# Performer prologue: folded query weights in PSUM banks of their own, the key loop's credits given at once, a DMA semaphore for the folded query weight

## The chip, the cores and the metric

The kernel runs on one core of one Trainium2 chip. The metric is device time in microseconds (us), the median of several runs; before the change it is 660.89 us. The work of a core is spread over engines that run their own instruction streams and wait for each other by semaphores: TensorE (PE, matmuls; PEld is its weight load), VectorE (DVE), ScalarE (ACT), GpSimd (POOL) and SyncE (SP), which here issues the DMA transfers.

## The reference

Six stages follow each other, each with its layer norm ahead and a residual sum behind: Performer attention, a cross attention, a mixture of experts, four spectral layers, a second cross attention, a routed expert layer. The change lies in the first stage alone. x is 8 x 128 tokens of 128 features, 16 heads of 64, 64 random features:

```
x = x + _L0_attn_ref(_layernorm(x), ...)
q = einsum('bnd,dhk->bnhk', x, Wq);  k, v likewise with Wk, Wv
data_dash = einsum('bnhd,md->bnhm', data * dn, proj)
diag = sum(square(data)) * (dn * dn) / 2
mx = max over m for the queries, one max over everything for the keys
features = ratio * (exp(data_dash - diag - mx) + 1e-6)
kv = einsum('bnhm,bnhd->bhmd', kf, v);  num = qf . kv;  den = qf . sum(kf)
attn = num / den, then Wo, layer norm, an ELU network, layer norm
```

## The kernel before

Data are float32 and tokens lie in 8 batches of 128. `stage_performer` has a prologue and a key loop; `performer_queries` follows with the query loop.

**Prologue.** DVE and POOL make the layer norm, PE turns the 8 normed batches into banks 6 and 7 of PSUM (L271), and ACT copies them out as xT (L309). The projection `proj` is folded into the key and the query weights: 8 products of wkT with proj2 (L280) fill PSUM banks 0 and 1, ACT copies them out, scaled, as wdk (L312); then 8 products of wqT fill **the same** banks 0 and 1, and ACT copies those out as wdq. So the second product waits for the first copy (`wde` >= 1), and also for both transfers that count on `in_wq` (wqT and wq, 32). Behind it PE waits for the second copy (`wde` >= 2), since the key loop's first matmul writes banks 0 and 1 again, and only then gives three credits, each an instruction of PE's sequencer.

**Key loop.** For each batch PE multiplies a copy of xT (xTp, two slots, copied by POOL, L219) with wk into banks 0 and 1, with wdk into banks 2 and 3, and with wv into banks 4 and 5 (L295; two products of 512 columns each, and a float32 product shows as two matmul records). ACT squares the first pair (L318), DVE sums the squares, takes the maximum and subtracts (L248 to L253), ACT copies the values (L321). Credits stand for free buffers: `v_in` lets POOL write xTp, `sq_ok` frees banks 0 and 1, `dk_ok` banks 2 and 3, `v_ok` banks 4 and 5. Loops are hardware loops of two batches a turn.

**Behind it** the query loop begins with x times wq (L491); a global maximum of the keys goes PE to DVE to PE to DVE to ACT to POOL before the first key feature is used.

SP issues all transfers of the stage ahead of it, in the order of its code.

Of the kernel before, what the change touches and what calls it, by code (L numbers as in the profile page):

```python
# [13 lines left out]
P = 128  # L14
# [111 lines left out]
def stage_performer(nc, S, A):  # L126
    with ExitStack() as ctx:
        def sb(name, shape, dt=F32):
# [23 lines left out]
        ones = S.ones  # L152

        in_x, in_id, in_row = sem("in_x"), sem("in_ident"), sem("in_rows")
        in_wk, in_wdk, in_wv, in_wq, in_wo, in_ffn = (sem(n) for n in (
            "in_wk", "in_wdk", "in_wv", "in_wq", "in_wo", "in_ffn"))

        with ExitStack() as c2:
            wqT = c2.enter_context(nc.sbuf_tensor("p_wqT", [P, NPAIR, D], F32))
# [5 lines left out]
                "a_dk_used", "a_pool"))  # L165
            m1, m2, m3, m4, m5 = (sem(n) for n in ("a_max1", "a_maxT", "a_max2", "a_maxbc", "a_max3"))
            kept = dict(wq=wq, wdq=wdq, wo=wo, xTp=xTp, vaug=vaug, ddk=ddk, sq=sq, diag=diag, nkmax=nkmax, epsk=epsk,
                        w1=w1, w2=w2, b1=b1, rows=rows, in_wo=in_wo, in_ffn=in_ffn, in_row=in_row, v_in=v_in, sq_ok=sq_ok, dk_ok=dk_ok, red_ok=red_ok,
                        consts=pchain, negated=m5)
            queries_pool, queries_act, queries_dve, queries_pe = performer_queries(nc, S, c2, kept)  # L170
            block = c2.enter_context(nc.Block())
# [1 line left out]
            @block.sync  # L173
            def _(sp):
                load(sp, xres[:], A["x"], in_x)
                load(sp, ident[:], A["ident"], in_id)
                load(sp, wkT[:], A["pwkT"], in_wdk)
                sp.wait_ge(cst, 1)
                load(sp, proj2[0:PD, 0:PM], A["projT"], in_wdk)
                load(sp, proj2[PD:P, PM:P], A["projT"], in_wdk)  # L180
                load(sp, wk[:], A["pwk"], in_wk)
                load(sp, wv[:], A["pwv"], in_wv)
                load(sp, wqT[:], A["pwqT"], in_wq)
                load(sp, wq[:], A["pwq"], in_wq)
                load(sp, wo[:], A["pwo"], in_wo)
                load(sp, w1[:], A["pw1"], in_ffn)
                load(sp, w2[:], A["pw2"], in_ffn)
                load(sp, b1[:], A["pb1"], in_ffn)
                load(sp, S.ctxT[:], A["ctxT"], S.in_x0)
                for i, n in enumerate("qkvo"):  # L190
                    load(sp, S.x0w[:, i], A["x0w" + n], S.in_x0)
                load(sp, S.headmask[:], A["headmask"], S.in_x0)
                load(sp, S.x0cols[:, 0:1], A["x0bq"], S.in_x0)
                load(sp, S.x0cols[:, 1:2], A["x0bk"], S.in_x0)
                load(sp, S.x0rows[:, 0], A["x0bv"].partition_broadcast(P), S.in_x0)
                load(sp, S.x0rows[:, 1], A["x0bo"].partition_broadcast(P), S.in_x0)
                for i, n in enumerate(("pln1g", "pln1b", "pln2g", "pln2b", "pb2")):
                    load(sp, rows[:, i, :], A[n].partition_broadcast(P), in_row)
# [23 lines left out]
            @block.vector  # L222
            def _(dve):
                dve.wait_ge(in_x, 16)
                for h in range(2):
                    for i in range(HB):
                        dve.bn_stats(stats[:, h, i], xres[:, HB * h + i]).then_inc(dstat, 1)
                    dve.wait_ge(dstat, HB * (h + 1))
                    for i in range(HB):
                        m = dve.bn_aggr(mv[:, h, i], stats[:, h, i])  # L230
                    m.then_inc(dmv, 1)
                for h in range(2):
                    dve.wait_ge(dmv, h + 1)
                    dve.wait_ge(rstd, h + 1)
                    for i in range(HB):
                        b = HB * h + i
                        m = dve.tensor_scalar(xhat[:, b], xres[:, b], mv[:, h, i, 0:1], S.rstd[:, h, i:i + 1],
                                              ALU.subtract, ALU.mult)
                    m.then_inc(hat, 1)

                dve.sem_inc(red_ok, 2)
                dve.sem_inc(dk_ok, 1)
                with dve.Fori(0, NB // 2) as i:
                    b = i * 2
                    for j in range(2):
                        dve.wait_ge(sq_ok, b + (j + 2))
                        dve.wait_ge(dk_ok, b + (j + 1))
                        dve.tensor_reduce(diag[:, j], sq[:, j].rearrange("p (h d) -> p h d", h=PH), AX.X, ALU.add  # L248
                                          ).then_inc(red_ok, 1)
                        dve.wait_ge(dk_in, b + (j + 1))  # L250
                        dve.tensor_reduce(kmax[:, bass.ds(b + j, 1)], psum[:, 2:4, :].rearrange("p a n -> p (a n)"), AX.X, ALU.max)
                        dve.wait_ge(red_ok, b + (j + 3))
                        dve.tensor_tensor(ddk[:, bass.ds(b + j, 1), :].rearrange("p o (h m) -> p (o h) m", h=PH),  # L253
                                          psum[:, 2:4, :].rearrange("p a (h m) -> p (a h) m", m=PM),
                                          diag[:, j, :, None].broadcast_to([P, PH, PM]),
                                          ALU.subtract).then_inc(dk_ok, 1)
                dve.wait_ge(dk_ok, NB + 1)
                dve.tensor_reduce(kmax1[:], kmax[:], AX.X, ALU.max).then_inc(m1, 1)
                dve.wait_ge(m2, 1)
                dve.tensor_reduce(kmaxn[:], psum[0:1, 6, 0:P], AX.X, ALU.max).then_inc(m3, 1)  # L260
                dve.wait_ge(m4, 1)
                dve.tensor_scalar(nkmax[:], psum[:, 7, 0:1], -1.0, None, ALU.mult).then_inc(m5, 1)
                queries_dve(dve)

            @block.tensor
            def _(pe):
                pe.wait_ge(in_id, 16)
                for h in range(2):
                    pe.wait_ge(hat, h + 1)
                    for i in range(HB):  # L270
                        m = pe.transpose(psum[:, 6 + h, i * P:(i + 1) * P], xhat[:, HB * h + i], ident[:])  # L271
                    m.then_inc(tp, 1)

                pe.wait_ge(in_wdk, 48)
                for n, w in enumerate((wkT, wqT)):
                    if n:
                        pe.wait_ge(in_wq, 32)
                        pe.wait_ge(wde, 1)
                    for q in range(NPAIR):
                        m = pe.matmul(psum[:, q // 4, (q % 4) * P:(q % 4 + 1) * P], w[:, q], proj2[:], start=True, stop=True)  # L280
                    m.then_inc(wdp, 1)
                pe.wait_ge(in_wk, 16)
                pe.wait_ge(in_wv, 16)
                pe.wait_ge(wde, 2)
                pe.sem_inc(v_in, 2)
                pe.sem_inc(sq_ok, 1)
                pe.sem_inc(v_ok, 1)
                with pe.Fori(0, NB // 2) as i:
                    b = i * 2
                    for j in range(2):  # L290
                        pe.wait_ge(xtp, b + (j + 1))
                        for (w, bank, done, used) in ((wk, 0, k_in, sq_ok), (wdk, 2, dk_in, dk_ok), (wv, 4, v_in, v_ok)):
                            pe.wait_ge(used, b + (j + 1))
                            for n in range(2):
                                m = pe.matmul(psum[:, bank + n, :], xTp[:, j], w[:, n * 512:(n + 1) * 512], start=True, stop=True)  # L295
                            m.then_inc(done, 1)
                queries_pe(pe, 0)
                pe.wait_ge(m1, 1)
                pe.transpose(psum[0:1, 6, 0:P], kmax1[:], ident[:]).then_inc(m2, 1)
                queries_pe(pe, 1)  # L300
                pe.wait_ge(m3, 1)
                pe.matmul(psum[:, 7, 0:1], ones[0:1, :], kmaxn[:], start=True, stop=True).then_inc(m4, 1)
                queries_pe(pe, 2)

            @block.scalar
            def _(act):
# [2 lines left out]
                    act.activation(xT[:, h * HALF:(h + 1) * HALF], psum[:, 6 + h], ACT.Copy).then_inc(xTr, 1)  # L309
                for n, w in enumerate((wdk, wdq)):  # L310
                    act.wait_ge(wdp, n + 1)
                    act.activation(w[:], psum[:, 0:2].rearrange("p a n -> p (a n)"), ACT.Copy, scale=DN).then_inc(wde, 1)  # L312
                with act.Fori(0, NB // 2) as i:
                    b = i * 2
                    for j in range(2):
# [11 lines left out]
def performer_queries(nc, S, ctx, L):  # L327
# [156 lines left out]
    def queries_pe(pe, part):  # L484
# [9 lines left out]
        def begin(part):  # L494
            if part == 0:
                pe.sem_inc(qfte, QF0)
                pe.sem_inc(atte, AT0)
                pe.sem_inc(nrm, NR0)
                pe.sem_inc(xo, XO0)
                pe.wait_ge(L["sq_ok"], NB + 1)  # L500
            else:
                pe.wait_ge(L["dk_ok"], NB + 1)
                pe.wait_ge(L["in_wo"], 16)
            project(0, 0, (part,))
# [1635 lines left out]
```

## Time and profile before

| | |
|---|---|
| median of 3 runs | 660.89 us (660.86 to 662.22) |
| the profiled execution | 661.13 us, its span 659.4 us |
| mean granted TensorE clock | 0.936 |
| busy: PE, DVE, ACT, POOL | 569.2, 459.9, 330.9, 82.7 us |
| DMA | 15.49 MB, 23 GB/s over the span |

The span runs from the first to the last instruction; the 1.73 us by which the execution's own time is longer lie around it. A busy PE is not a PE at its peak: at the granted clock 0.5 (1.2 GHz) the same matmul is busy about twice as long as at 1.0 (2.4 GHz).

### The profile page before, as it was taken

The numbers are of one execution on the slowest core, as the hardware profiler recorded it, in microseconds if no ns is written. First come the engines' busy times: TensorE is split into PE (matmuls) and PEld (weight loads), VectorE is DVE, ScalarE is ACT, GpSimd is POOL, SyncE is SP. The second block draws the span as 40 slices with busy tenths as digits, with TensorE's granted clock in tenths as the row PEclk, the third lists the DMA queues.
The fourth block names the chain that finished last, engine by engine and source line by source line (L and its number), as shares of the span: only waits on it lengthen the run. The fifth ranks groups of instructions, "written<-read, shape, count | busy, mean of one in ns | idle before, by whom it ended". The sixth has DMA issues, their size and how long they took to land. (4 is left out here: it accounts for less than half of the span.)

```text
span 659.4 us, 9085 instructions
## 1 busy us (share of the span) xinstructions
PE 569.2 (86%) x3201; PEld 332.0 (50%) x3201; DVE 459.9 (70%) x1004; ACT 330.9 (50%) x564; POOL 82.7 (13%) x96
## 2 busy tenths in 40 slices
PE   4899699999967997899997569999999999988675
PEld 3344377786643555456665223554545545445434
DVE  2466646686655774644455789999999999972864
ACT  2343345454446774322221365776786767834640
POOL 2000221210152220100000200102101111001010
PEclk9899789999959999899999599999999999998858
DMA  8100000000030000410100500000000000000000
GB/s 314 23 0 0 1 1 1 2 1 1 1 96 1 1 2 2 161 33 18 31 16 6 183 0 0 1 1 0 0 1 0 1 0 1 0 0 2 1 0 33
DMA packets 11001, 15.49 MB, mean 23 GB/s; under 512 B 2769, under 2 KB 7761, under 8 KB 10705
## 3 DMA queue, kind: packets, MB, share of 16 engines
q1 hardware_dynamic: 10960, 14.97, 7.1%
q8 instruction: 24, 0.39, 0.2%
q14 instruction: 17, 0.13, 0.1%
HBM read 14.44 MB, written 0.52 MB: 23 GB/s over the span
## 5 line engine op out<-in xcount | busy, mean ns | idle before, releaser
L1620 PE MATMUL psum<-l_xnT,l_wqkv 128*128 128x512 f32 x96 | 51.6, 635 | 8.9 <-issue 7.0
L1431 DVE TENSOR_TENSOR l_r<-l_r,l_t 128x1024 f32<-128x1024 f32 x48 | 57.2, 1219 | 0.1
L1431 DVE TENSOR_TENSOR l_t<-l_q 128x1024 f32<-128x1024 f32 (+1 forms) x32 | 55.4, 1752 | 0.0
L1338 POOL TENSOR_TENSOR rstd<-rstd,nhalf 128x4 f32<-128x4 f32 x16 | 24.5, 1532 | 202.3 <-DVE rstd L1375 202.3
L1103 ACT ACTIVATE m_sg<-psum 128x512 f32<-128x512 f32 x32 | 19.0, 597 | 56.8 <-PE psum L1201 56.7
L1509 ACT ACTIVATE l_q<-psum,l_cols 128x512 f32<-128x512 f32 x48 | 32.7, 682 | 26.8 <-PE psum L1620 26.8
L1137 DVE TENSOR_TENSOR m_fT<-m_sg,psum 128x512 f32<-128x512 f32 x32 | 21.9, 688 | 31.0 <-ACT m_sg L1103 30.9
L1200 PE MATMUL psum<-xT,m_wg 128*128 128x512 f32 x64 | 33.1, 598 | 1.5 <-DVE m_fT L1137 1.5
L1209 PEld LDWEIGHTS psum<-m_wd,m_fT 128*128 128x128 f32 x256 | 30.8, 192 | 6.7 <-issue 6.7
L1201 PE MATMUL psum<-xT,m_wu 128*128 128x512 f32 x64 | 32.7, 592 | 0.0
L1620 PEld LDWEIGHTS psum<-l_xnT,l_wqkv 128*128 128x128 f32 x96 | 17.2, 198 | 30.0 <-issue 30.0
L1669 PEld LDWEIGHTS psum<-l_wm,l_g 128*128 128x128 f32 x256 | 29.8, 192 | 3.8 <-issue 3.8
L874 DVE TENSOR_REDUCE x_min<-psum 128x4 f32<-128x512 f32 x32 | 21.9, 688 | 14.0 <-PE psum L993 13.3
L1209 PE MATMUL psum<-m_wd,m_fT 128*128 (+1 forms) x256 | 30.8, 275 | 0.0
L1660 PE MATMUL psum<-l_xnT,l_wf 128*128 128x512 f32 x64 | 29.8, 609 | 0.9
L1669 PE MATMUL psum<-l_wm,l_g 128*128 128x128 f32 x256 | 29.9, 275 | 0.0
L1524 ACT ACTIVATE l_q<-psum,l_cols 128x512 f32<-128x512 f32 x24 | 16.5, 687 | 23.4 <-PE psum L1625 23.4
L1625 PE MATMUL psum<-l_q,l_minus_turn 128*128 128x512 f32 x48 | 25.7, 617 | 2.8 <-ACT l_q L1519 2.8
L248 DVE TENSOR_REDUCE p_diag<-p_sq 128x16 f32<-128x1024 f32 x8 | 9.8, 1220 | 25.3 <-ACT p_sq L318 25.3
L1144 DVE SCALAR_TENSOR_TENSOR xres<-psum,m_r,xres 128x128 f32<-128x128 f32 x64 | 18.0, 345 | 10.1 <-PE psum L1209 10.1
L359 POOL TENSOR_TENSOR p_kf<-p_kf,p_epsk 128x1024 f32<-128x1024 f32 x8 | 15.1, 1893 | 66.7 <-ACT p_kf L368 66.7
L1631 PE MATMUL psum<-l_r,l_hneg 128*128 128x512 f32 x48 | 22.4, 596 | 1.0 <-DVE l_r L1431 1.0
(265 smaller groups left out, 1253.0 us busy)
## 6 DMA issues: line engine op xcount, KB each, us to landing
l_wqkv<-in_lwqkv_dram SPq DMA_DIRECT2D x4, 384.0 KB, 5.1
m_wg<-in_mwg_dram SPq DMA_DIRECT2D x8, 128.0 KB, 2.3
m_wu<-in_mwu_dram SPq DMA_DIRECT2D x8, 128.0 KB, 2.4
m_wd<-in_mwd_dram SPq DMA_DIRECT2D x1, 1024.0 KB, 6.0
l_wf<-in_lwf_dram SPq DMA_DIRECT2D x4, 256.0 KB, 5.4
l_wm<-in_lwm_dram SPq DMA_DIRECT2D x1, 1024.0 KB, 8.3
xres<-in_x_dram SPq DMA_DIRECT2D x1, 512.0 KB, 3.5
p_wkT<-in_pwkT_dram SPq DMA_DIRECT2D x1, 512.0 KB, 4.0
```

The costliest lines, as they stand in the source:

```text
L874: dve.tensor_reduce(mn[:, j, h], s, AX.X, ALU.min).then_inc(mnr, 1)
L1200: pe.matmul(psum[:, h], wg[:, j, fb * P:(fb + 1) * P], xT[:, h * HALF:(h + 1) * HALF], start=True, stop=True)
L1201: pe.matmul(psum[:, 2 + h], wu[:, j, fb * P:(fb + 1) * P], xT[:, h * HALF:(h + 1) * HALF], start=True, stop=True).then_inc(gu, 1)
L1209: m = pe.matmul(psum[:, 4 + 2 * j + h, q * P:(q + 1) * P], fT[:, j, 2 * fb + h, q * P:(q + 1) * P], wd[:, one(e * MFB + fb), :].rearrange( ...
L1338: pool.tensor_tensor(S.rstd[:, h], S.rstd[:, h], S.nhalf[:, 0:HB], ALU.pow).then_inc(N.rstd, 1)
L1431: dve.tensor_tensor(out, x, y, op).then_inc(ham, 1)
L1509: act.activation(Q[:, h, 2 * (c_ % 2), KQV[c_ // 2]], psum[:, Q_BANK[n]], ACT.Identity, bias=cols[:, l, LQB + c_:LQB + c_ + 1]).then_inc(q ...
L1620: pe.matmul(psum[:, Q_BANK[n]], wqkv[:, l, ORDER[n]], xnT[:, h], start=True, stop=True).then_inc(q_in, 1)
L1625: pe.matmul(psum[:, Q_BANK[X_AT[n]]], turn_[:], Q[:, u % 2, 3, KQV[n]], start=False, stop=True, skip_group_check=True).then_inc(red, 1)
L1631: m = pe.matmul(psum[:, 7], (hneg if k else hart)[:], R[:, u % 2, k], start=(k == 0), stop=(k == 3))
L1660: pe.matmul(psum[:, 4 + f % 3], wf[:, l, f * P:(f + 1) * P], xnT[:, h], start=True, stop=True).then_inc(h_in, 1)
L1669: m = pe.matmul(psum[:, 7, k * P:(k + 1) * P], gT[:, h, f, k * P:(k + 1) * P], wm[:, l * LFB + f], start=False, stop=(f == LFB - 1 and k = ...
```

## The change

The two folds get banks of their own (wkT's banks 0 and 1, wqT's banks 2 and 3), so the second product waits for no copy. wqT's transfer counts on a semaphore of its own, `in_wdq`; the wait for wq goes to the first product of the query loop. PE gives its three credits at the very start of its stream instead of behind the second copy, and waits ahead of the key loop for the first copy only (`wde` >= 1). The credit for banks 2 and 3, which DVE gave at once, is now given behind a wait for the second copy (`wde` >= 2).

```diff
             @block.sync
-                load(sp, wqT[:], A["pwqT"], in_wq)
+                load(sp, wqT[:], A["pwqT"], in_wdq)
                 load(sp, wq[:], A["pwq"], in_wq)
...
             @block.vector
                 dve.sem_inc(red_ok, 2)
+                dve.wait_ge(wde, 2)
                 dve.sem_inc(dk_ok, 1)
                 with dve.Fori(0, NB // 2) as i:
...
             @block.tensor
+                pe.sem_inc(v_in, 2)
+                pe.sem_inc(sq_ok, 1)
+                pe.sem_inc(v_ok, 1)
                 pe.wait_ge(in_id, 16)
...
                 for n, w in enumerate((wkT, wqT)):
                     if n:
-                        pe.wait_ge(in_wq, 32)
-                        pe.wait_ge(wde, 1)
+                        pe.wait_ge(in_wdq, 16)
                     for q in range(NPAIR):
-                        m = pe.matmul(psum[:, q // 4, (q % 4) * P:(q % 4 + 1) * P], w[:, q], proj2[:], start=True, stop=True)
+                        m = pe.matmul(psum[:, 2 * n + q // 4, (q % 4) * P:(q % 4 + 1) * P], w[:, q], proj2[:], start=True, stop=True)
                     m.then_inc(wdp, 1)
                 pe.wait_ge(in_wk, 16)
                 pe.wait_ge(in_wv, 16)
-                pe.wait_ge(wde, 2)
-                pe.sem_inc(v_in, 2)
-                pe.sem_inc(sq_ok, 1)
-                pe.sem_inc(v_ok, 1)
+                pe.wait_ge(wde, 1)
                 with pe.Fori(0, NB // 2) as i:
...
             @block.scalar
                     act.wait_ge(wdp, n + 1)
-                    act.activation(w[:], psum[:, 0:2].rearrange("p a n -> p (a n)"), ACT.Copy, scale=DN).then_inc(wde, 1)
+                    act.activation(w[:], psum[:, 2 * n:2 * n + 2].rearrange("p a n -> p (a n)"), ACT.Copy, scale=DN).then_inc(wde, 1)
...
                 pe.wait_ge(L["sq_ok"], NB + 1)
+                pe.wait_ge(L["in_wq"], 16)
```

No engine's instructions change places except PE's three credits, which the listing of the order leaves out; what changes is what stands in the waits. On PE, from the turns to the first product of the key loop, before (a_hat: normed batches; a_wd: copies of folded weights; a_sq, a_xTp, a_dk_used, a_v: the credits):

```order
L271 MATMUL psum<-ident,xhat 128x128 [waits a_hat]
L280 MATMUL psum<-p_proj,p_wkT 128x128 [waits in_wdk]
L280 MATMUL psum<-p_proj,p_wqT 128x128 [waits a_wd,in_wq]
L288 UNCONDITIONAL_BRANCH [waits a_wd,in_wk,in_wv]
L295 MATMUL psum<-p_wk,p_xTp 128x512 [waits a_sq,a_xTp]
L295 MATMUL psum<-p_wdk,p_xTp 128x512 [waits a_dk_used]
```

and the same rows now:

```order
L275 MATMUL psum<-ident,xhat 128x128 [waits a_hat]
L283 MATMUL psum<-p_proj,p_wkT 128x128 [waits in_wdk]
L283 MATMUL psum<-p_proj,p_wqT 128x128 [waits in_wdq]
L288 UNCONDITIONAL_BRANCH [waits a_wd,in_wv,in_wk]
L295 MATMUL psum<-p_wk,p_xTp 128x512 [waits a_sq,a_xTp]
L295 MATMUL psum<-p_wdk,p_xTp 128x512 [waits a_dk_used]
```

The wqT product has lost a_wd; the loop's entry (the branch) waits for a_wd still, but for the first copy, no longer for the second. On DVE, at the entry of its key loop, the difference is

```order
-L243 UNCONDITIONAL_BRANCH
-L243 ISA
-L247 REGISTER_ALU [waits a_sq]
-L248 TENSOR_REDUCE p_diag<-p_sq 128x16 [waits a_dk_used]
-L251 ISA [waits a_dk_psum]
+L244 UNCONDITIONAL_BRANCH [waits a_wd]
+L244 ISA
+L248 REGISTER_ALU [waits a_sq]
+L249 TENSOR_REDUCE p_diag<-p_sq 128x16 [waits a_dk_used]
+L252 ISA [waits a_dk_psum]
```

where one wait, for the second copy, has come ahead of the loop.

## Rows read from the trace of the kernel before

**Rows 1.** The page: span, then the granted clock in 40 slices.

```profile
span 659.4 us, 9085 instructions
PEclk9899789999959999899999599999999999998858
```

**Rows 2.** Timeline of PE: start, duration, line, tile; in brackets idle before.

```profile
10.64 2.73 PE L280 MATMUL psum<-p_proj,p_wkT 128*128 128x128 f32 x16
14.58 2.02 PE L280 MATMUL psum<-p_proj,p_wqT 128*128 128x128 f32 x16 [1.21 <-ACT p_wdk L312]
18.57 3.23 PE L295 MATMUL psum<-p_wk,p_xTp 128*128 128x512 f32 x4 [1.97 <-POOL p_xTp L219]
21.60 2.34 PE L295 MATMUL psum<-p_wdk,p_xTp 128*128 128x512 f32 x4
25.49 1.88 PE L295 MATMUL psum<-p_wk,p_xTp 128*128 128x512 f32 x4
27.21 1.88 PE L295 MATMUL psum<-p_wdk,p_xTp 128*128 128x512 f32 x4
30.64 1.88 PE L295 MATMUL psum<-p_wk,p_xTp 128*128 128x512 f32 x4
35.79 1.88 PE L295 MATMUL psum<-p_wk,p_xTp 128*128 128x512 f32 x4
61.54 1.88 PE L491 MATMUL psum<-p_wq,xT 128*128 128x512 f32 x4
```

**Rows 3.** Timeline of ACT, from the copies of xT to the folded weights.

```profile
10.89 0.60 ACT L309 ACTIVATE xT<-psum 128x512 f32<-128x512 f32 x1 [0.69 <-PE psum L271]
13.41 1.02 ACT L312 ACTIVATE p_wdk<-psum 128x1024 f32<-128x1024 f32 x1 [1.93 <-PE psum L280]
16.64 1.02 ACT L312 ACTIVATE p_wdq<-psum 128x1024 f32<-128x1024 f32 x1 [2.20 <-PE psum L280]
```

**Rows 4.** Timeline of POOL: the first two copies of xT.

```profile
18.03 0.53 POOL L219 COPY p_xTp<-xT 128x128 f32 x2 [9.58 <-PEq L285]
```

**Rows 5.** Stretches: busy time (and count) by engine, granted clock, DMA share, GB/s.

```profile
core 0: us, PE busy (x) PEld busy (x) DVE busy (x) ACT busy (x) POOL busy (x), PEclk, DMA share, GB/s
16.60:18.57 1.97, 0.00 (x1) 0.03 (x1) 0.00 (x0) 1.02 (x1) 0.53 (x2) 1.00 0.92 141
18.00:19.00 1.00, 0.43 (x1) 0.30 (x2) 0.00 (x0) 0.00 (x0) 0.53 (x2) 1.00 0.13 8
19.00:20.00 1.00, 1.00 (x3) 0.41 (x2) 0.00 (x0) 0.00 (x0) 0.00 (x0) 0.55 0.53 39
18.57:25.49 6.92, 6.92 (x12) 2.94 (x13) 2.49 (x3) 1.02 (x1) 0.00 (x0) 0.75 0.11 10
30.64:61.54 30.90, 30.90 (x73) 13.66 (x72) 20.89 (x19) 12.29 (x12) 1.74 (x6) 1.00 0.00 0
```

**Rows 6.** SP's timeline: issues of three weights.

```profile
3.97 0.43 SPq L39 DMA_DIRECT2D p_wv<-in_pwv_dram  x1
4.44 0.43 SPq L39 DMA_DIRECT2D p_wqT<-in_pwqT_dram  x1
4.92 0.45 SPq L39 DMA_DIRECT2D p_wq<-in_pwq_dram  x1
```

**Rows 7.** DMA, 0.5 to 70 us: all packets, its queues, issues with us to landing.

```profile
DMA packets 3904, 5.55 MB, mean 80 GB/s; under 512 B 1088, under 2 KB 2624, under 8 KB 3904
q1 hardware_dynamic: 3904, 5.55, 25.0%
p_wv<-in_pwv_dram SPq DMA_DIRECT2D x1, 512.0 KB, 5.8
p_wqT<-in_pwqT_dram SPq DMA_DIRECT2D x1, 512.0 KB, 6.6
p_wq<-in_pwq_dram SPq DMA_DIRECT2D x1, 512.0 KB, 7.4
```

**Rows 8.** Waits over the span: who waited for whom, us, times, longest.

```profile
DVE stats L227 <- DMA xres<-in_x_dram: 4.3, 1, 4.3
```

**Rows 9.** Stretches behind the key loop, columns as in Rows 5.

```profile
65.56:68.96 3.40, 0.00 (x0) 0.00 (x0) 3.24 (x4) 1.15 (x1) 1.89 (x1) 1.00 0.00 0
71.49:77.13 5.64, 5.64 (x7) 2.49 (x8) 0.80 (x1) 1.86 (x2) 1.89 (x1) 0.50 0.01 3
83.95:87.37 3.42, 3.42 (x8) 1.86 (x7) 1.56 (x4) 0.00 (x0) 1.33 (x1) 0.50 0.00 0
```

More of the change, by code:

```diff
@@ L154, in stage_performer @@
         in_x, in_id, in_row = sem("in_x"), sem("in_ident"), sem("in_rows")
-        in_wk, in_wdk, in_wv, in_wq, in_wo, in_ffn = (sem(n) for n in (
-            "in_wk", "in_wdk", "in_wv", "in_wq", "in_wo", "in_ffn"))
+        in_wk, in_wdk, in_wv, in_wdq, in_wq, in_wo, in_ffn = (sem(n) for n in (
+            "in_wk", "in_wdk", "in_wv", "in_wdq", "in_wq", "in_wo", "in_ffn"))
         with ExitStack() as c2:
@@ L167, in stage_performer @@
             kept = dict(wq=wq, wdq=wdq, wo=wo, xTp=xTp, vaug=vaug, ddk=ddk, sq=sq, diag=diag, nkmax=nkmax, epsk=epsk,
-                        w1=w1, w2=w2, b1=b1, rows=rows, in_wo=in_wo, in_ffn=in_ffn, in_row=in_row, v_in=v_in, sq_ok=sq_ok, dk_ok=dk_ok, red_ok=red_ok,
+                        w1=w1, w2=w2, b1=b1, rows=rows, in_wq=in_wq, in_wo=in_wo, in_ffn=in_ffn, in_row=in_row, v_in=v_in, sq_ok=sq_ok, dk_ok=dk_ok, red_ok=red_ok,
                         consts=pchain, negated=m5)
```

## The prediction

> **What bounds the kernel now.** I read the page first, then the timelines of PE, ACT and POOL over the first 66 us, then tables of stretches with the granted clock, and last the transfers and waits. The change touches only what happens ahead of the key loop, so the question is whether that stretch sets the end.
>
> In PE's timeline [rows 2] the wkT product ends by the model at 10.64 + 2.73 = 13.37 us. PE then waits 1.21 us for ACT, which copies banks 0 and 1 from 13.41 for 1.02 us [rows 3], before the wqT product starts at 14.58. That one ends at 16.60, ACT copies from 16.64 to 17.66 [rows 3], POOL then writes xTp from 18.03, after 9.58 us of idleness that PE's sequencer ended [rows 4], and the key loop starts at 18.57 [rows 2]. From 16.60 to 18.57 PE does nothing [rows 5]. So a chain of PE, ACT, PE, ACT, PE's credits and POOL stands ahead of the loop, and PE is idle in both of its links of ACT.
>
> In the loop PE is the bound: from 30.64 to 61.54 it is busy 30.90 of 30.90 us, while DVE has 20.89 and ACT 12.29 [rows 5]. A batch there takes 30.64 - 25.49 = 5.15 us, and the next the same (35.79 - 30.64) [rows 2]. The first batch took 25.49 - 18.57 = 6.92 us, at a mean granted clock of 0.75 [rows 2, 5]. The clock was 1.00 from 18 to 19 us and 0.55 from 19 to 20 [rows 5]: it fell to its lower level (1.2 GHz) just after PE's idle 1.97 us, with the new matmuls already running. That idle time thus shows twice in the trace, as itself and as 6.92 - 5.15 = 1.77 us of slower matmuls.
>
> Behind the loop nothing is tied to an absolute time that could absorb an earlier end: over the whole span the list of waits has one wait of a computing engine for a transfer, DVE's 4.3 us for x at the start [rows 8]. The query loop's first product follows the key loop without a gap (61.54 [rows 2]). What the key loop ends earlier, the kernel should end earlier.
>
> **The change, part by part.**
>
> *Own banks for the folded query weights.* The wqT product no longer waits for the first copy. How soon can it follow wkT? Modelled ends overlap the next start when matmuls run back to back: 25.49 + 1.88 = 27.37, but the next group starts at 27.21 [rows 2], so 0.16 is tail. wqT starts at 13.37 - 0.16 = 13.21 instead of 14.58. Its own duration stays, 2.02 less the tail, 1.86; a matmul behind it can start at 13.21 + 1.86 = 15.07.
>
> *The transfer.* wqT is issued at 4.44 and lands 6.6 us later, at 11.0 [rows 6, 7], 2.2 us before it is needed. Before, PE also waited for wq, at 4.92 + 7.4 = 12.3 [rows 6, 7], which was below 14.58 as well. So the semaphore of its own takes away no wait that the trace shows: 0. Without it the wait for wq would still have passed by 12.3, under 13.21. The new wait for wq at 61.54 less the gain is 44 us late: 0. Values and keys: wv lands at 3.97 + 5.8 = 9.8 [rows 6, 7]; 0.
>
> *The loop's entry.* It waits for the first copy, done at 13.41 + 1.02 = 14.43 [rows 3], under 15.07 by 0.64. The banks 0 and 1 are then free.
>
> *Credits at once.* POOL needs v_in and xT. xT is whole at 10.89 + 0.60 = 11.49 [rows 3], so POOL can copy its two slots from about 11.5 for 0.53 us [rows 4], under wkT's product. Before, the way from the second copy's end to the first key matmul took 18.57 - 17.66 = 0.91 us: three credits, POOL's copy and the jump into the loop. Of these only the jump remains, and it is PE's sequencer's, which runs ahead of its matmuls: the jump back every two batches leaves no mark, the batches across it (25.49 to 30.64) and inside a turn (30.64 to 35.79) both taking 5.15 [rows 2]. I take 0; the other end is the whole 0.91.
>
> *The credit of banks 2 and 3.* This is the one wait that is added on a path. wqT's results now lie there, so batch 0's wdk product must wait until ACT has copied them and DVE has passed the credit on. DVE waits with nothing behind it but the loop itself, whose first work comes after the first squares. wqT ends at 15.07 + 0.16 = 15.23; ACT starts 0.04 later (as 13.37 to 13.41 [rows 2, 3]) and needs 1.02: 16.29. The way ACT, another sequencer, a third engine took 17.66 to 18.03 = 0.37 before, with three credits in it [rows 3, 4]; at most that here, so the credit is there by 16.66. The wdk product follows wk after 27.21 - 25.49 = 1.72, at 16.79 [rows 2]. It is in time by 0.13 us. Price 0; were the hops slower by 0.3, it would cost about 0.2.
>
> *Start of the loop.* 15.07 instead of 18.57: 3.50 us.
>
> *The clock.* PE now works without a break from 10.64 through wkT, wqT and the first batch; the idle 1.21 and 1.97 us are gone, and the trace shows no fall where PE was busy throughout (30.64 to 61.54 at 1.00 [rows 5]). So I let the first batch run at full pace, 5.15 instead of 6.92: 1.77 us more.
>
> The sum is 3.50 + 1.77 = 5.27 us. Against the profiled execution's 661.13 this gives 655.86; that execution lies 0.24 above the median of 660.89, so the forecast on the median is 660.89 - 5.27 = **655.6 us**.
>
> *What the shift does behind the key loop.* Later stretches also run at the lower level, each behind a stretch in which PE was idle: 71.49 to 77.13 behind the 3.40 us from 65.56 to 68.96, and 83.95 to 87.37 [rows 9]; the page's clock row has more near the middle and the end [rows 1]. Where exactly the clock turns need not move along with the program, so one of these may become longer or shorter. I price that by the one measured case, 1.77 us either way: 653.8 to 657.4 about the forecast.
>
> **The rivals.**
>
> *B. Only the waits come back, not the clock.* The fall at 19 us may hang on more than the two idle stretches, or the median's executions may not have had it in batch 0. For it: the clock was still 1.00 up to 19 us and fell when PE had already been at work since 18.57, so the turn is not tied tightly to the idle time. Against it: the stretch of lower clock is adjacent to the idle time and to nothing else. Gain 3.50, 657.4 us. The Trainium skill (TensorE: Matmul & The Clock Gate, Part 1) says that the point at which the clock turns is not tied to the kernel's start and differs from run to run; by that rule some executions of the kernel before would lack the fall, and the comparison would return 657.4 for them. One profile can't show that; the three runs, which lie within 1.4 us, allow it.
>
> *C. A later wait takes the gain.* The candidates are banks 2 and 3 (the credit through DVE) and the loop's entry. Both at their upper ends, 0.2 + 0.91, leave 4.16: 656.7, which lies inside the first case. To eat all of 5.27, the credit would have to be visible only about 5 us late, and ACT, which makes the copy, has only the first copy to do between 11.49 and then. No change would also come if the key loop didn't set the end, with some later stage waiting for a transfer; the single wait for a transfer [rows 8] speaks against it. 660.9 us.
>
> *D. Slower: code of the loop must be fetched.* The jump into the key loop comes now in the middle of the weight transfers, and there is no longer a wait of PE that would cover a fetch. Were the loop's code not on the chip, the fetch would queue with the weights, as wq did, 7.4 us [rows 7]. From 13.21 on, that puts the loop's start at 20.6, 2.0 behind 18.57, and the clock falls as before: 662.9 us. It decides from a fetch of 5.4 us on (18.57 - 13.21). Against it: between 0.5 and 70 us all 3904 packets are of the one data queue [rows 7], so no code was fetched there, and the same jump before took less than 0.91 us.
>
> **How the numbers follow.** The forecast's case (both terms, with a low stretch of the clock more or less behind) 0.66; B 0.21; C 0.08, half of it with a part of the gain left; D or a like loss 0.05. The range: the first case spans 653.8 to 657.4, and I take 653.7 as the low end. B has its middle at 657.4, and the same 1.77 spreads it, so I reach to 658.2, which takes in somewhat more than half of B. That leaves out about 0.07 of the first case's edges, 0.07 of B, and most of C and D, some 0.2 together. Runs of this kernel tell about 0.2% (1.3 us) from no change. Faster by more than that: the first case, B and half of C, 0.66 + 0.21 + 0.04 = 0.91. Within it: 0.05, slower: 0.04.
>
> **What would show it.** In the profile of the changed kernel: the wqT product starts right behind wkT's, near 13.2; POOL's first xTp copies near 11.5; the first L295 matmul near 15.1; batch 0's wdk product 1.7 us behind its wk product, not later; the second batch 5.15 us behind the first, with the granted clock 1.00 throughout to 61 us; the query loop's first product near 56.3. The sum fails if the granted clock falls between 15 and 25 us all the same (B), if PE's row names DVE or ACT as the releaser of the first wdk product with more than some tenths idle (C), if PE's sequencer is idle ahead of the first key matmul (D), or if the query loop starts 5 us earlier and the span is yet less than 4 us shorter (later stretches of lower clock).

## The result and the profile after

Over 12 executions each, the changed kernel takes 658.0 us in the median (656.3 to 664.7) against 661.82 of the kernel before; the ratio of the two kernels' times, with all executions in it, is 0.9966, with a 95% interval of 0.995 to 0.9982. By it the change makes the kernel faster by 0.34%, some 2.2 us, where 5.27 (0.8%) were forecast. The 12 times lie in two groups: eight at 656.3 to 658.4 and four at 661.7 to 664.7. The median of 658.0 lies in the lower group, 3.8 us under that of the kernel before; it is inside the forecast range of 653.7 to 658.2, 2.4 us above the forecast of 655.6.

The page of the profiled execution, 657.87 us, one of the lower group; columns as in [rows 1]:

```profile
span 656.1 us, 9084 instructions
PEclk9999799999969999999999599999999999998758
```

The span is 3.3 us shorter. The prologue does what was worked out; PE's timeline, with the rows that answer to [rows 2]:

```profile
10.84 2.71 PE L283 MATMUL psum<-p_proj,p_wkT 128*128 128x128 f32 x16
13.38 1.95 PE L283 MATMUL psum<-p_proj,p_wqT 128*128 128x128 f32 x16
15.17 1.88 PE L295 MATMUL psum<-p_wk,p_xTp 128*128 128x512 f32 x4
16.89 1.88 PE L295 MATMUL psum<-p_wdk,p_xTp 128*128 128x512 f32 x4
20.32 1.88 PE L295 MATMUL psum<-p_wk,p_xTp 128*128 128x512 f32 x4
56.38 1.88 PE L491 MATMUL psum<-p_wq,xT 128*128 128x512 f32 x4
```

No row has idle time ahead of it: wqT follows wkT at once, the key loop follows wqT, the wdk product comes 1.72 us behind wk, batch 2 comes 5.15 behind batch 1. POOL and ACT, answering to [rows 3, 4]:

```profile
11.95 0.53 POOL L219 COPY p_xTp<-xT 128x128 f32 x2 [3.29 <-ACT xT L309]
15.37 1.02 ACT L312 ACTIVATE p_wdq<-psum 128x1024 f32<-128x1024 f32 x1 [0.76 <-PE psum L283]
```

The stretches that answer to [rows 5], and one behind them:

```profile
15.17:20.32 5.15, 5.15 (x14) 2.28 (x13) 2.06 (x2) 2.05 (x2) 0.00 (x0) 1.00 0.89 133
20.32:56.38 36.06, 36.06 (x86) 15.94 (x85) 24.50 (x22) 14.34 (x14) 2.03 (x7) 1.00 0.00 0
77.28:84.10 6.82, 6.79 (x34) 5.01 (x35) 1.56 (x4) 1.13 (x2) 1.89 (x1) 0.50 0.00 0
```

The clock stays at 1.00 through the first batch and the whole key loop. The query loop's first product starts 61.54 - 56.38 = 5.16 us earlier, or 5.37 counted from PE's first turn (its first matmul, L275, which turns a normed batch), which this execution begins 0.21 later, at 8.68 instead of 8.47. But the last row is a low stretch of 6.8 us, where before 3.4 us stood [rows 9]. In it PE makes the first numerators (L530) and the next query product. After:

```profile
77.31 3.25 PE L530 MATMUL psum<-p_kvb,p_qfT 64*128 64x65 f32 x28 [2.74 <-DVE p_kv_last L434]
81.08 3.39 PE L491 MATMUL psum<-p_wq,xT 128*128 128x512 f32 x4
```

and the same pieces of work before:

```profile
82.21 1.78 PE L529 MATMUL psum<-p_kvb,p_qfT 64*128 64x65 f32 x28 [2.14 <-DVE p_kv_last L434]
84.51 3.30 PE L491 MATMUL psum<-p_wq,xT 128*128 128x512 f32 x4
```

The numerators took 1.78 us and take 3.25. The lead at the query product behind them is 84.51 - 81.08 = 3.43 us, and 3.3 at the end. In this execution the prologue and the first batch gained 5.4 us and the query loop gave 1.8 back.

### The profile page after: what moved, and what is told of

Same layout as the page of the kernel before. It is cut to its first block and busy times, and to the rows that moved or that the text cites. A ratio compares the mean times of both kernels' runs of the same rounds, so it can differ in the third digit from the quotient of the medians.

```text
span 656.1 us, 9084 instructions
## 1 busy us (share of the span) xinstructions
PE 568.4 (87%) x3201; PEld 333.0 (51%) x3201; DVE 459.9 (70%) x1004; ACT 330.9 (50%) x564; POOL 82.7 (13%) x96
```

## The experiments

Theory T: what is lost behind the prologue is lost in stretches of low clock, whose place and length depend on where the clock happens to turn, not on the change itself. U: the slower executions have a slower prologue. V: the query loop's loss is not the clock's. W: the loss at the experts only goes along.

**The changed kernel again, twice.** No edit.

> The changed kernel once more, for the spread of its times and a second trace. Theory T (the clock's later turns): batch 2 of the key loop again starts 5.2 us earlier than in the trace before; the loss lies behind it, in stretches of low clock behind PE's idle waits. The executions spread over 656 to 658.5 and near 662, and one near 662 would show 8 us or more of additional low clock somewhere behind 56 us. Rival U (the prologue): the slower executions have a cold clock in the prologue or the key loop, so that the key loop ends later in them.

> The changed kernel a third time, on the same chip as the run with one product at the router. Theory T: a third of the executions at 661.5 or above; in the trace, the lead over the trace before is 4.5 to 5.4 us at the query loop's first product in any case, and what is left at 95 us is near 3.5 if the second low stretch of the query loop is the longer one (6.8) and near 5 if it is the shorter one (3.4).

r1 gave 658.08 us (ratio 0.9964, 0.9935 to 0.9992), r2 657.48 (0.9952, 0.9925 to 0.9979). Five and four of 12 executions were at 661.5 us or above; with the first 12 that is 13 of 36. Both traces are of such executions (661.73 and 662.08 us). Their prologues are fast: the lead at the query loop's first product, counted from PE's first turn, is 5.05 and 4.86 us. U falls. The query loop takes 1.9 and 1.8 back, and another 3.0 goes at the first expert of the mixture of experts. The kernel before has longer executions too, but fewer: of its 81 executions timed here (beside the result and beside r1, m0 and r2), 74 lie at 659.8 to 663.1 us and 7 at 666.0 to 668.5. No trace was taken of one of the 7, so that they lose at the same places is not shown. PE's timeline there, in r1:

```profile
268.30 2.82 PE L1221 MATMUL psum<-m_router,xT 128*128 128x8 f32 x16 [0.78 <-ACT xT L122]
270.97 2.06 PE L1201 MATMUL psum<-xT,m_wg 128*128 128x512 f32 x2
272.82 1.91 PE L1202 MATMUL psum<-xT,m_wu 128*128 128x512 f32 x2
274.53 1.73 PE L1201 MATMUL psum<-xT,m_wg 128*128 128x512 f32 x2
```

and in the trace of the lower group:

```profile
267.94 1.92 PE L1221 MATMUL psum<-m_router,xT 128*128 128x8 f32 x16 [0.78 <-ACT xT L122]
269.72 1.10 PE L1201 MATMUL psum<-xT,m_wg 128*128 128x512 f32 x2
270.66 1.02 PE L1202 MATMUL psum<-xT,m_wu 128*128 128x512 f32 x2
271.52 1.02 PE L1201 MATMUL psum<-xT,m_wg 128*128 128x512 f32 x2
```

The same 6.7 us, in r1 and then in the lower group:

```profile
269.20:275.90 6.70, 6.70 (x16) 3.94 (x16) 2.86 (x12) 2.14 (x3) 0.00 (x0) 0.50 0.38 157
```

```profile
269.20:275.90 6.70, 6.28 (x19) 2.82 (x20) 4.91 (x19) 4.16 (x6) 0.00 (x0) 1.00 0.34 140
```

Same work, half the clock: the products of the first expert take 1.7 to 2.1 us instead of 1.0 to 1.1.

**Products added in the query loop's idle time,** to the kernel before (w1) and to the changed one (w2). Nothing reads them.

```diff
+def fill(pe, S, n):
+    for _ in range(n):
+        pe.matmul(S.psum[:, 6], S.ident[:], S.xT[:, 0:HALF], start=True, stop=True)
...
+            if n == 0:
+                fill(pe, S, 2)
             numerators(n, j, n + 2)
...
+        fill(pe, S, 3)
         keys_values(0, 0)
+        fill(pe, S, 1)
         pe.wait_ge(sqr, 1)
```

> The kernel before, with six products of 512 columns added that nobody reads (3 ahead of the first key features, 1 behind them, 2 ahead of the first numerators), in idle time of PE. Theory T: the low stretches of 71 to 77 and 84 to 87 us go, and with them 2.8 + 1.6 us at most; 657 to 659.5 us. Rival U says nothing of it beyond that the first batch stays at 6.9 us.

> The changed kernel with the same six products. Theory T: no low stretch between 13 and 170 us, the lead of 5.2 us over the kernel before with the same products is still 5.0 to 5.4 at 90 us of the trace, and what is then left of it at the end depends on the later turns (gain 3.4 to 6.8). Rival V (the loss in the query loop is not the clock's): the lead falls to 3.4 at 90 us as without the products.

w1 gave 660.46 us (0.9951, 0.9921 to 0.9982), w2 652.49 (0.9873, 0.9839 to 0.9907). From 60 to 100 us the clock stays up; w1, then w2:

```profile
60.00:100.00 40.00, 37.79 (x301) 23.35 (x300) 25.96 (x41) 17.05 (x17) 10.03 (x6) 1.00 0.01 1
```

```profile
60.00:100.00 40.00, 37.80 (x334) 25.23 (x333) 24.30 (x42) 17.81 (x18) 11.93 (x7) 1.00 0.01 1
```

and the first numerators start at 80.37 and 75.46 us:

```profile
80.37 1.78 PE L534 MATMUL psum<-p_kvb,p_qfT 64*128 64x65 f32 x28 [1.01 <-DVE p_kv_last L439]
```

```profile
75.46 1.78 PE L535 MATMUL psum<-p_kvb,p_qfT 64*128 64x65 f32 x28 [1.01 <-DVE p_kv_last L439]
```

The lead is 61.91 - 57.01 = 4.90 us at the query loop's first product and 80.37 - 75.46 = 4.91 here, so with the clock up the query loop takes nothing. V falls. (It is not quite the expected 5.2, since the clock rose later in w2's prologue.) The products gain 3.9 us in the query loop (32.85 to 28.95, in the table below), of the 4.4 at most that were expected. But w1's 660.46 misses the expected 657 to 659.5: in its trace, of an execution of 661.37, the gain is lost again at the first expert, as in r1. Three of its twelve executions, at 656.2 to 657.2, keep it. Two of w2's six executions are near 657; no trace shows where those two lose.

**A later start.** Two products ahead of the changed kernel's key loop.

```diff
                 pe.wait_ge(wde, 1)
+                pe.wait_ge(xTr, 2)
+                fill(pe, S, 2)
                 with pe.Fori(0, NB // 2) as i:
```

> The changed kernel with two products of 512 columns, which nobody reads, ahead of the key loop: PE stays busy and the loop starts 1.7 us later. Theory T: the lead at the key loop's end is 3.5 instead of 5.2, but the second low stretch of the query loop is then shorter, and the end moves by less than 0.9 us. Rival V: the end moves by the whole 1.7 us.

658.56 us (0.9944, 0.9915 to 0.9972), 0.5 above r1's 658.08, which ran with it on the same chip. The loop starts 16.95 - 15.17 = 1.8 us later than in the trace after:

```profile
15.24 1.88 PE L71 MATMUL psum<-xT,ident 128*128 128x512 f32 x4
16.95 1.88 PE L302 MATMUL psum<-p_wk,p_xTp 128*128 128x512 f32 x4
```

but the span is 656.4, 0.3 more. The second low stretch was the shorter one, as T has it; the first was longer than foreseen (10.2 us instead of 6.8). So 1.8 us of prologue are worth 0.3 us between these two traces. The times say somewhat more: one of d1's twelve executions lies above 661.5 and five of r1's, and the medians of the others are 658.1 and 657.2, 0.9 apart.

**Parts of the change in the kernel before.** Banks 2 and 3 for wqT alone (p1), the credits alone (p2), and neither, but products that keep PE busy in the two waits of the prologue (c1).

```diff
p1:  -                        pe.wait_ge(wde, 1)
     -  ... psum[:, q // 4, ...      +  ... psum[:, 2 * n + q // 4, ...
     -  ... psum[:, 0:2] ...         +  ... psum[:, 2 * n:2 * n + 2] ...
p2:  +                pe.sem_inc(v_in, 2); sq_ok, v_ok     # at the start of PE's stream
     -                pe.sem_inc(v_in, 2); sq_ok, v_ok     # ahead of the key loop
c1:  +                        pe.wait_ge(xTr, 2)
     +                        fill(pe, S, 1)
                              pe.wait_ge(wde, 1)
     +                fill(pe, S, 2)
                      pe.wait_ge(wde, 2)
```

> The kernel before with banks 2 and 3 for the wqT product alone; credits and waits for the second copy and for wq as before. The wqT product starts at 13.2 to 13.4 us, the second copy ends near 16.3, and the key loop starts 0.9 behind it, near 17.3: 1.3 of the 3.5 us. PE is idle for some 2 us still ahead of the loop; whether the first batch takes 5.15 or up to 6.9 us tells whether the one idle stretch is enough for the clock to fall.

> The kernel before with the three credits at the start of PE's stream alone. POOL's first copies move to 11.5 us; the way from the second copy's end (17.7) to the first key product shrinks from 0.9 to 0.1 to 0.5 us, so the key loop starts 0.4 to 0.8 us earlier; PE's first idle wait of 1.2 us stays.

> The kernel before with three products of 512 columns, which nobody reads, in the two idle waits of the prologue (one ahead of the wqT product, two ahead of the key loop), all waits as before. Theory T (the slow first batch is the clock's answer to the two waits): no low clock between 13 and 60 us, the key loop starts at 18.6 to 19.0, batch 2 follows 5.15 us behind it instead of 6.92. Rival (the first batch is slow for something else, as a first use of the banks or the weights): 6.9 us still.

p1, one execution, 658.39 us:

```profile
13.64 1.95 PE L279 MATMUL psum<-p_proj,p_wqT 128*128 128x128 f32 x16
17.56 1.96 PE L294 MATMUL psum<-p_wk,p_xTp 128*128 128x512 f32 x4 [1.97 <-POOL p_xTp L219]
22.79 1.88 PE L294 MATMUL psum<-p_wk,p_xTp 128*128 128x512 f32 x4
```

p2, one execution, 664.76 us:

```profile
18.35 1.96 PE L295 MATMUL psum<-p_wk,p_xTp 128*128 128x512 f32 x4 [1.52 <-ACT p_wdq L312]
23.58 1.88 PE L295 MATMUL psum<-p_wk,p_xTp 128*128 128x512 f32 x4
```

The banks move the loop's start by 18.57 - 17.56 = 1.0 us, or 1.2 counted from the first turn; the credits shorten PE's second wait from 1.97 to 1.52, by 0.45. In both, the first batch takes 5.2 us instead of 6.9: in one trace each, neither the second wait alone (p1) nor both with the second one shortened (p2) brought the clock down, while in w1, which has both in full and whose clock first rose at 12.85 us, between p2's 12.76 and p1's 12.96, it fell. The first wait alone was not run. p1 keeps its lead of 2.9 us to the end; p2's 1.9 us are taken by the query loop (1.8), and 3.0 more go at the experts, so that a shorter prologue ends in a longer execution.

c1 was 660.39 us over 10 executions (1.0002, 0.9981 to 1.0022):

```profile
17.35 1.88 PE L71 MATMUL psum<-xT,ident 128*128 128x512 f32 x4
19.40 1.96 PE L303 MATMUL psum<-p_wk,p_xTp 128*128 128x512 f32 x4 [0.17 <-POOL p_xTp L224]
24.63 1.88 PE L303 MATMUL psum<-p_wk,p_xTp 128*128 128x512 f32 x4
```

The first batch takes 5.23 us: its slowness was the clock's, not that of a first use of the banks. The loop starts at 19.40, 0.8 later than before and above the expected 18.6 to 19.0, as the clock first rose at 15.0 us in this execution and at 12.3 in the trace before; so here 1.7 is gained and 0.8 lost. Over ten executions, eight at 659.4 to 661.4 and two near 665.4, nothing measurable is left.

**The kernel before again.**

> The kernel before once more, for a second trace. Theory T: the key loop starts at 18.4 to 19.2 us; the point of the clock's turns may differ from the first trace, and with it the first batch (5.15 to 6.92 us); the end within 659 to 663 us.

660.95 us. Key loop at 18.57, batch 2 at 25.49, as in [rows 2]:

```profile
18.57 3.42 PE L295 MATMUL psum<-p_wk,p_xTp 128*128 128x512 f32 x4 [1.97 <-POOL p_xTp L219]
25.49 1.88 PE L295 MATMUL psum<-p_wk,p_xTp 128*128 128x512 f32 x4
```

**The query loop in all traces.** Eleven traces share the query loop's code, ten of them in the table and d1 below it; w1 and w2 have the added products. From its first product to the second batch's numerators, beside the place where the first low stretch begins (counted from the first product of the key features, L511 of the kernel before) and the length of the second low stretch:

| trace | low begins, us behind L511 | second low stretch, us | loop, us |
|---|---|---|---|
| after | -0.17 | 6.8 | 34.67 |
| r1 | 0.19 | 6.8 | 34.74 |
| p2 | 0.32 | 6.8 | 34.65 |
| r2 | 0.38 | 6.8 | 34.60 |
| m2 (below) | 0.53 | 6.8 | 34.48 |
| m0 (below) | 0.76 | 3.4 | 32.62 |
| r3 | 1.15 | 3.4 | 32.70 |
| p1 | 1.31 | 3.4 | 32.83 |
| before | 1.34 | 3.4 | 32.85 |
| c1 | 1.55 | 3.4 | 32.95 |
| w1, w2 | no low stretch | none | 28.95 |

The loss of 1.6 to 1.9 us against the trace before is there or not, and in the ten traces of the table the place of the turn separates the two without an exception; a faster prologue alone does not (p1 and m0 have one and lose nothing). Only d1, whose first stretch began 1.65 us ahead and was longer, lies between, at 33.44.

This place is tied to the clock's first rise, in the prologue. In after, r1, r2, m0, m2 and d1 the query loop's first low stretch begins 51.2 us behind that rise, in p1, p2 and c1 54.6, in before and r3 58.0. A late rise delays the work by about half as much as the stretch: in m0 the rise comes 1.74 us later than in after (14.16 and 12.42), the first product of the key features 0.79 later (64.59 and 63.80). Of the five traces of the changed kernel's query loop behind its own prologue, the four with the rise at 12.42 to 13.85 have the longer second stretch, m0 with the latest has the shorter. And where the rise comes at nearly the same time, at 12.28 before and 12.42 after, the first low stretch, before and then after,

```profile
70.30:77.13 6.83, 5.64 (x7) 2.52 (x8) 1.71 (x4) 3.05 (x3) 1.89 (x1) 0.50 0.01 2
```

```profile
63.62:70.45 6.83, 5.28 (x36) 3.31 (x37) 2.43 (x5) 2.10 (x2) 2.02 (x2) 0.50 0.01 2
```

begins 6.68 us earlier and the first product of the key features only 5.16 (68.96 and 63.80). Between these two traces the change moved the low stretch 1.5 us ahead of where it had lain in the work.

**One product ahead of the router of the experts,** in the changed kernel (m0, m2 the same again) and in w2's (m1).

```diff
                 pe.wait_ge(S.in_router, 32)
+                keep_warm(pe, S, 7, 1)
                 pe.wait_ge(N.xT, 2)
```

> The changed kernel with one product of 512 columns, which nobody reads, in PE's wait ahead of the router of the mixture of experts. Theory T (the slower executions lose 3 us at the first expert, where the clock falls a second time): no execution near 662 and above, all within 656 to 659.5, the median about 657.5. Rival W (the slower executions come from somewhere else, and the fall there only goes along): some 4 of 12 executions are near 662 still.

> The changed kernel with the one product ahead of the router once more, for more executions beside the six. Theory T: again none at 661.5 or above; the fastest group 656 to 658.5. Rival W: a third of them there.

> The changed kernel with the six products of the query loop and the one of the mixture of experts. Theory T: all executions at 651.5 to 653.5, none near 657 as two of six were without the one at the experts. Rival W: the same two groups, 652 and 657.

m0: 657.8 us (0.9949, 0.9936 to 0.9962), six executions of 656.2 to 658.5. m2: 656.8 (0.992, 0.9894 to 0.9946), twelve of 656.2 to 659.1. None of these 18 is at 661.5 or above, where 13 of 36 without the product are (4 of the 12 of r2, on m2's chip). W falls. In m2's trace the first expert runs at full clock:

```profile
269.20:275.90 6.70, 6.28 (x23) 3.12 (x22) 4.58 (x18) 4.02 (x5) 0.00 (x0) 1.00 0.41 171
```

From the cross attention's first product (L748 of the kernel before, `psum<-ctxT,x0w`) to the fifth expert's first one it takes 150.8 to 151.0 us in ten traces and 154.0 in four (r1, r2, p2, w1), all four with the additional low stretch. m0's trace also has the shorter second low stretch of the query loop:

```profile
77.67 2.06 PE L530 MATMUL psum<-p_kvb,p_qfT 64*128 64x65 f32 x28 [2.14 <-DVE p_kv_last L434]
80.24 2.97 PE L491 MATMUL psum<-p_wq,xT 128*128 128x512 f32 x4
```

and there the whole lead arrives: it is 61.54 - 57.17 = 4.4 us at the query loop's first product, and the span is 654.5 us against 659.4 before, a time of 656.23.

m1 is 652.79 us (0.9883, 0.9864 to 0.9903), five of six executions at 652.2 to 653.8 and one at 656.1, where all were expected at 651.5 to 653.5. It beats both the kernel before and the changed one, but not w2 (652.49): six executions of each don't show that the router's product gains anything once the query loop's products are there.

## Why the prediction was wrong

*The prologue* came out as worked out. wqT at 13.38 (13.2 forecast), the loop at 15.17 (15.07), the first batch 5.15, the query loop's first product at 56.38 (56.3). POOL's first copies came at 11.95, not 11.5, and cost nothing. The lead counted from PE's first turn is 5.37, 5.05 and 4.86 us in the three traces of the changed kernel, 5.27 forecast; it is smaller where the clock first rose later.

*The credit of banks 2 and 3* was in time: 1.72 us from wk to wdk, with the second copy from 15.37 to 16.39. The loop's entry cost nothing, and the transfers' semaphore had nothing to show.

*The clock term* was right in size, 1.77 us: c1 and the change show it by different means. I ascribed it to both waits together; p1 (the first one gone) and p2 (the second one 0.45 us shorter) show, with one trace each, that less than the removal of both was enough.

*The step that failed* is the one on what the shift does behind the key loop. I took it as 0, with 1.77 either way: "one of these may become longer or shorter", and wrote that what the key loop ends earlier, the kernel should end earlier. It is not a spread about zero. In all three traces of the changed kernel the query loop's second low stretch is the longer one, and 1.8 to 1.9 us go; in two of the three the first expert falls to the low level besides, 3.0 us, and the stages behind it take 0.6 and 0.8 more (0.7 in m2, without the fall at the first expert). For r1 that makes 5.05 - 1.9 - 3.0 - 0.6 = -0.4: all of the gain is gone. One third of the executions end so, the others keep about 3.5, and the measured 2.2 us lies between. The last of the prediction's signs is the one that came: the query loop starts 5 us earlier and the span is less than 4 us shorter (5.16 and 3.3). What the prediction lacked is that the query loop's first low stretch keeps its distance to the first rise and not its place in the work: in the trace after it begins 1.5 us ahead of its old place, and the second one is twice as long.

*The rivals.* B (the clock's term fails to come back) did not happen: the clock stayed up in every trace of the changed kernel's first batch. The sentence on which it leaned, that the point at which the clock turns differs from run to run (the Trainium skill, TensorE: Matmul & The Clock Gate, Part 1), agrees with the traces: in the changed kernel the first rise lay at 12.4, 13.1 and 13.5 us. I used it for the one low stretch that the change removes; for those that it leaves, where the turn's place decides the result, I took a spread about zero. C named two places for a later wait, both in the prologue; neither waits. D did not occur.

What stays open: why the turn's place decides between the shorter and the longer stretch, why the first expert falls to the low level in some executions, and how the first rise is spread over executions (12.1 to 15.0 us in the 14 traces). The trace after shows that the change can itself bring the turn to the worse place, and m0 that the full gain can come; how often, the times alone don't tell, since 656.2 to 658.4 us hold both.

## What to carry to other kernels

A microsecond gained ahead of stretches in which PE idles and the clock falls is not a microsecond at the end: list the low stretches behind the change, and price each as lost or not by what the work in it takes at the two levels, rather than as a spread about zero. Where the times of one kernel fall into groups, take a trace of each group before explaining the median. A few products that nobody reads, in idle time of PE ahead of dense work, were worth more here than the change itself (0.9966): in the changed kernel they took the ratio to the kernel before from 0.9964 (r1) to 0.9873 (w2, on the same chip).

## What the runs showed of the hardware beyond expectation

Behind two idle waits of PE in the prologue (1.2 and 2.0 us) the clock fell in all three traces with that prologue (before, r3 and w1); behind the second alone (2.0 in p1) it did not, nor behind the shortened pair (1.2 and 1.5 in p2), in one trace each. A low stretch costs by the work that lies in it: the numerators 1.78 or 3.25 us, the first expert's pairs of products 1.0 or 2.0. And code behind the prologue that did not change takes longer in some executions: in r2 the query loop, the way to the fifth expert and the rest take 1.8, 3.0 and 0.8 us more than in the trace before. The query loop's first low stretch did not move with the work: it began 51.2 us behind the first rise in all six traces from the changed kernel's prologue that have one there, wherever the work stood.
